# Attention scores of ten head pairs as three fp32r products of high and low parts, in place of plain fp32 products

## The chip, the cores and the metric

One Trainium2 chip, 8 cores. Each core works on 2 of the 16 batches, with no exchange between cores. The metric is the device time in microseconds of the slowest core for one launch; lower is better.

## The reference, cut to what matters

Inputs are x (16, 512, 128), the attention weights (3, 16 heads, 64, 128) and (128, 1024), and the weights of a mixture of eight experts. The block is: half a mixture step, attention, half a mixture step, each after a layer norm and added to x.

```python
qkv = einsum('bsm,qhdm->bqhsd', norm(x), W_qkv)
Q, K = rotate_first_32_columns(qkv[:, :2])       # cos and sin tables
scores = einsum('bhqd,bhkd->bhqk', Q, K)         # causal, / sqrt(64)
out = softmax(scores) @ V                        # then W_o, added to x
x + 0.5 * sum over the top 2 of 8 experts of p_e * (norm(x) @ Wi[e] @ Wo[e])
```

## The kernel before, in words

Each engine has its own program, written out by hand, with semaphores between them. After a prologue (expert products, the first mixture step of batch 0, the first projections) the body runs 16 **turns**, one for each pair of heads: turn n deals with pair n = 8 b + p, where b is the batch of the core and p the pair in it. Turn 0 is written differently from the rest ("not started"); in turns 14 and 15 there is no pair left to project. The epilogue holds the last mixture step.

In a turn TensorE does, in this order (`body`, lines 630 to 659): `scores` of unit 0, the transposes of unit 2 of the pair before (`turn_probs`), the projection of Q for pair n+2, `scores` of unit 1, the projection of K for pair n+2, `weigh_values` of pair n-1, the transposes of unit 0, `spread_den`, `scores` of unit 2, and the transposes of unit 1, one head at a time; between them stand extras from a table (V values, expert products Y, output projections O, and T and L, the transposes and logits of a norm). A pair's causal scores lie in four row blocks i of 128 queries by (i+1)*128 keys. Unit 0 is block 3 (512 columns), unit 1 is blocks 2 and 0 (384 and 128), unit 2 is block 1 (256). Each block is one product for each of the two heads (line 498): the head's 64 rows of `rot`, 128 queries stationary, the keys moving, in plain fp32. The two heads lie in the upper and lower 64 partitions and go to two different banks. Five banks turn over among the units; a unit's banks come free when ScalarE has copied out the transposed probabilities of an earlier unit (lines 488 to 491).

ScalarE in a turn (`body`, lines 815 to 839): `copy_pt` of unit 2 of the pair before, `exps` of unit 0, extras, `exps` of unit 1 (line 752), `copy_pt` of unit 0 (line 764), `copy_r` (line 774), the first head's `copy_pt` of unit 1, `exps` of unit 2, extras (V copies, line 742), the second head's `copy_pt` of unit 1.

VectorE in a turn (`body`, lines 1203 to 1234): `maxima` of unit 0 (line 1097), `rotate` of Q for pair n+2 (lines 1056 and 1057), `maxima` of unit 1, `rotate` of K, places "b", "c", "d" for work of its own from the table VECTOR, `maxima` of unit 2, `normalise` (line 1122), `invert` (lines 1107 and 1110) and further extras (line 1013 weighs experts). VECTOR puts the norm of batch 1 or of the second mixture step and the gates into turns with p = 0, 1, 2, 4, 5: in turns 2 and 13 the gates (lines 975 to 997) stand at "b", in turn 5 the statistics of the attention norm, in turn 9 the subtraction of the mean (line 912).

GpSimd finishes the rotation (`sum_rotated`): a product (line 1264) and a sum (line 1270) for Q and the same for K, each 128x512 with both inputs in SBUF. The sum raises `qk_sum`, on which the scores of that pair wait (line 487). It also adds up the experts' parts (lines 1284 to 1294).

Elsewhere the kernel already has products in three passes of high and low parts (`split_product`, lines 384 to 388, and `project`, lines 474 to 478): high and low are fp32r tiles, made by a ScalarE copy (rounding) and a VectorE subtraction (what the rounding left), as `xT_hi` and `xT_lo` in lines 690 to 692 and 932.

Of the kernel before, what the change touches and what calls it, by code (L numbers as in the profile page):

```python
# [5 lines left out]
F32 = mybir.dt.float32  # L6
F32R = mybir.dt.float32r
# [5 lines left out]
P = 128  # L13
# [35 lines left out]
TAIL_TILES = (2, 3)  # L49

EXTRAS = {
# [136 lines left out]
def build(nc, x, w_qkv, w_o, w_r, w_i, w_out, cos_q, sin_q, cos_k, sin_k, ident_d, rank_d, mask_d, out):  # L191
    outer = ExitStack()
    with outer:
# [23 lines left out]
        with ExitStack() as st:  # L217
            def asb(name, shape, dt=F32):
                return sb(name, shape, dt, st)

            def asem(name):
                return sem(name, st)
# [42 lines left out]
            V = asb("V", [P, QT, H * DK])  # L265
            rot = asb("rot", [P, 3, 4, S])
            zeros = asb("zeros", [P, S], F32R)

            probs = asb("probs", [P, 2, PROB_COLS])
            probsT = asb("probsT", [P, 2, QT, S])  # L270
# [52 lines left out]
                asem(n) for n in ("scores_ready", "max_done", "exp_done", "pt_ready", "pt_copied"))  # L323
            pv_ready, inv_done, wide_done, o_done = (
                asem(n) for n in ("pv_ready", "inv_done", "wide_done", "o_done"))
            O_BANK = 7
            tokens = x.rearrange("b (t p) d -> p (b t) d", p=P)
            FIRST_ROTATED = [(0, 2), (0, 0), (1, 2), (1, 0)]
# [20 lines left out]
            def unit_no(pair, u, a):  # L349
                return pair * 6 + 2 * u + a  # L350
# [21 lines left out]
            with nc.Block() as block:  # L372

                @block.tensor
                def _(pe):
# [105 lines left out]
                    def scores(b, p, u):  # L481


                        pair, r = pair_no(b, 0, p), pair_no(b, 0, p) % 3
                        if u == 0:

                            pe.wait_ge(qk_sum, 2 * pair + 2)
                        taken_before = unit_no(pair, u, 1) - len(UNIT_BANKS)
                        if taken_before >= 0:

                            pe.wait_ge(pt_copied, taken_before + 1)
                        if pair == 0 and u == 2:

                            pe.wait_ge(shared_read_dve, shared.read["dve"]("K", 0, 0, 1))
                        for i in UNITS[u]:
                            at, n, q = SCORE_AT[i], (i + 1) * P, slice(i * P, (i + 1) * P)
                            for a in range(2):
                                mm = pe.matmul(unit_bank(pair, u, a)[:, at:at + n], rot[OWN[a], r, 0, q], rot[OWN[a], r, 2, 0:n],  # L498
                                               start=(i == UNITS[u][0]), stop=(i == UNITS[u][-1]), skip_group_check=True)
                                if i == UNITS[u][-1]:  # L500
                                    mm.then_inc(scores_ready, 1)

                    def turn_probs(b, sh, p, u, heads=(0, 1)):

# [174 lines left out]
                def _(act):  # L679
# [64 lines left out]
                    def exps(b, p, u):  # L744

                        pair = pair_no(b, 0, p)
                        for a in range(2):
# [5 lines left out]
                                                    bias=negmax[:, a, i:i + 1], accum_out=den[:, p % 2, i, a:a + 1])  # L753
                            ex.then_inc(exp_done, 1)

                    def copy_pt(b, sh, p, u, heads=(0, 1)):

                        pair = pair_no(b, sh, p)
                        for a in heads:

                            act.wait_ge(pt_ready, unit_no(pair, u, a) + 1)
                            for i in UNITS[u]:
                                of = unit_bank(pair, u, a)[:, SCORE_AT[i]:SCORE_AT[i] + (i + 1) * P]
                                cp = act.activation(probsT[:, a, 0:i + 1, i * P:(i + 1) * P],  # L764
                                                    of.rearrange("p (j c) -> p j c", c=P), ACT.Copy)
                            cp.then_inc(pt_copied, 1)
# [48 lines left out]
                    def body(b, first, last):  # L815
                        for p in range(NPAIR):
                            sh, pp = before(p)
                            nsh, pn = after(p, 1)
                            started = not (first and p == 0)

                            if started:
                                copy_pt(b, sh, pp, 2)
                            route_exps(b, p, "mid", first, last)
                            exps(b, p, 0)
                            run(extras(p, "mid", first, last), b, first)
                            if started:
                                exps(b, p, 1)
                                copy_pt(b, 0, p, 0)
                            else:
                                copy_pt(b, 0, p, 0)  # L830
                                exps(b, p, 1)
                            if started:
                                copy_r(b, sh, pp, first and p == 1)
                            run(extras(p, "post", first, last), b, first)
                            copy_pt(b, 0, p, 1, (0,))
                            exps(b, p, 2)
                            run(extras(p, "end", first, last), b, first)
                            copy_pt(b, 0, p, 1, (1,))
                            run(extras(p, "late", first, last), b, first)
# [16 lines left out]
                def _(dve):  # L856
# [194 lines left out]
                    def rotate(b, sh, p, n):  # L1051
# [4 lines left out]
                        dve.tensor_tensor(rot[:, r, n, :], o, tables[:, n, :], ALU.mult)  # L1056
                        dve.stream_shuffle(rot[:, r, n + 1, :], o, mask=swap).then_inc(shared_read_dve, 1)  # L1057

                    def first_pair():

                        swap = [(i + ROPE // 2) % ROPE for i in range(ROPE)]
                        bank = {"K": bank_of("K", 0, 0, 0)}
                        dve.tensor_tensor(rot[:, 0, 3, :], bank["K"], tables[:, 3, :], ALU.mult).then_inc(first_sin, 1)
                        dve.tensor_tensor(rot[:, 0, 2, :], bank["K"], tables[:, 2, :], ALU.mult).then_inc(shared_read_dve, 1)
                        bank["Q"] = bank_of("Q", 0, 0, 0)

                        dve.wait_ge(first_sin, 1)
                        dve.stream_shuffle(rot[:, 0, 3, :], rot[:, 0, 3, :], mask=swap).then_inc(first_turned, 1)

                        dve.wait_ge(first_raw, 1)  # L1070
                        dve.tensor_tensor(rot[:, 0, 1, :], bank["Q"], tables[:, 1, :], ALU.mult).then_inc(shared_read_dve, 1)

                        dve.wait_ge(shared_read_dve, shared.read["dve"]("Q", 0, 0, 0))
                        dve.stream_shuffle(rot[:, 0, 1, :], rot[:, 0, 1, :], mask=swap).then_inc(first_turned, 1)

                        dve.wait_ge(first_turned, 1)

                        dve.wait_ge(shared_read_dve, shared.read["dve"]("K", 0, 0, 0))
                        dve.tensor_tensor(rot[:, 0, 2, :], rot[:, 0, 2, :], rot[:, 0, 3, :], ALU.subtract).then_inc(qk_sum, 1)

                        dve.wait_ge(first_turned, 2)

                        dve.wait_ge(first_cos, 1)
                        dve.tensor_tensor(rot[:, 0, 0, :], rot[:, 0, 0, :], rot[:, 0, 1, :], ALU.subtract).then_inc(qk_sum, 1)
# [118 lines left out]
                    def body(b, first, last):  # L1203
                        for p in range(NPAIR):
                            sh, pp = before(p)
                            nsh, pn = after(p, 2)
                            started, more = not (first and p == 0), not (last and nsh)

                            maxima(b, p, 0)
                            own(b, p, "a", first, last)  # L1210
                            if not started:
                                rotate(0, 0, 1, 0)
                            elif more:
                                rotate(b, nsh, pn, 0)
                            run(extras(p, "mid", first, last), b)
                            maxima(b, p, 1)
                            if started and more:
                                rotate(b, nsh, pn, 2)
                            own(b, p, "b", first, last)
                            own(b, p, "c", first, last)  # L1220
                            own(b, p, "d", first, last)
                            maxima(b, p, 2)
                            run(extras(p, "post", first, last), b)
                            own(b, p, "n", first, last)
                            if started:
                                normalise(b, sh, pp, first)
                            run(extras(p, "end", first, last), b)
                            own(b, p, "e", first, last)
                            invert(b, 0, p)
                            if not started:  # L1230
                                rotate(b, nsh, pn, 0)
                                rotate(b, nsh, pn, 2)
                            own(b, p, "f", first, last)
                            run(extras(p, "late", first, last), b)
# [245 lines left out]
```

## Time and profile before

| | us |
|---|---|
| median of 3 runs | 257.07 |
| the 3 runs | 257.65, 257.07, 255.99 |
| the profiled execution, its own time | 256.27 |
| span of its slowest core (core 7), from the first to the last instruction | 254.5 |
| spans of the 8 cores | 252.7 to 254.5 |
| mean granted TensorE clock of the cores | 0.987 to 0.993 |

The trace is that of the profiled execution on core 7; times in rows are from the start of its span. The own time is 1.8 us longer than the span, which lies before and after it. On this core turn 0 begins at 34.2 us; turns 1 to 15 begin at 49.3, 61.4, 72.5, 87.5, 101.1, 112.7, 124.2, 136.1, 149.7, 162.2, 172.4, 184.0, 196.3, 206.8 and 218.0, and the epilogue runs from about 228 to 254.5. A row of the timeline gives start, duration, engine, line, operation, names, shapes, count, and in brackets the idle time before it and what ended it. PE is the TensorE matmul, PEld its weight load, DVE is VectorE, ACT is ScalarE, POOL is GpSimd. A plain fp32 product appears as two PE rows, an fp32r product as one.

### The profile page before, as it was taken

The numbers are of one execution on the slowest core, as the hardware profiler recorded it, in microseconds if no ns is written. First come the engines' busy times: TensorE is split into PE (matmuls) and PEld (weight loads), VectorE is DVE, ScalarE is ACT, GpSimd is POOL, SyncE is SP. The second block draws the span as 40 slices with busy tenths as digits, with TensorE's granted clock in tenths as the row PEclk, the third lists the DMA queues.
The fourth block names the chain that finished last, engine by engine and source line by source line (L and its number), as shares of the span: only waits on it lengthen the run. The fifth ranks groups of instructions, "written<-read, shape, count | busy, mean of one in ns | idle before, by whom it ended". The sixth has DMA issues, their size and how long they took to land.

```text
span 254.5 us, 4465 instructions; the slowest of 8 cores (252.7 to 254.5 us)
## 1 busy us (share of the span) xinstructions
PE 236.0 (93%) x1418; PEld 157.8 (62%) x1418; DVE 186.4 (73%) x629; ACT 158.5 (62%) x488; POOL 125.2 (49%) x124
## 2 busy tenths in 40 slices
PE   7899987799989999989999999999999999999980
PEld 6688755466555757555766675565758556667760
DVE  3497688776997886987766649778585995753596
ACT  2257238377748365677668676778766679682733
POOL 3035449594649767856280807263543340404854
PEclk9999999999999999999999999999999999999996
DMA  6990000000000000000000000000000000000011
GB/s 99 318 331 24 0 0 1 0 3 1 0 4 0 0 3 1 1 3 0 0 3 0 1 3 1 0 3 0 0 4 0 0 3 1 1 3 0 0 41 41
DMA packets 4326, 5.69 MB, mean 22 GB/s; under 512 B 592, under 2 KB 2896, under 8 KB 4176
## 3 DMA queue, kind: packets, MB, share of 16 engines
q1 hardware_dynamic: 3744, 5.22, 7.2%
q10 hardware_dynamic: 560, 0.20, 0.3%
q8 instruction: 11, 0.18, 0.3%
q14 instruction: 11, 0.09, 0.1%
HBM read 4.89 MB, written 0.52 MB: 21 GB/s over the span
## 4 chain that ended last, share of the span: by engine, by line
PE 78%; DVE 8%; ACT 6%; POOL 3%; DMA 2%; issue 2%; SPq 0%; DVEq 0%; POOLq 0%; ACTq 0%
PE banks L498 16%; PE banks L512 14%; PE banks L532 13%; PE banks L565 6%; PE banks L393 5%; PE banks L474 4%; PE banks L386 4%; PE banks L387 3%; PE banks L388 3%; ACT probs L752 3%; PE banks L478 3%; PE banks L475 3%; DMA probsT<-in_L_ffn_Wo_dram 2%; PE banks L545 2%; ACT probsT L764 2%
## 5 line engine op out<-in xcount | busy, mean ns | idle before, releaser
L752 ACT ACTIVATE probs<-probs,negmax 128x512 f32<-128x512 f32 (+3 forms) x128 | 70.6, 556 | 24.3 <-DVE negmax L1097 24.3
L1097 DVE CUSTOM_DVE_ANT_0 probs<-banks,causal 128x512 f32<-128x512 f32 (+3 forms) x128 | 56.0, 485 | 31.0 <-PE banks L498 30.8
L764 ACT ACTIVATE probsT<-banks 128x512 f32<-128x512 f32 (+3 forms) x128 | 48.6, 435 | 31.3 <-PE banks L512 31.0
L1264 POOL TENSOR_TENSOR rot<-rot,tables 128x512 f32<-128x512 f32 x30 | 38.8, 1293 | 59.4 <-DVE rot L1057 58.2
L512 PEld LDWEIGHTS banks<-ident,probs 128*128 128x128 f32 x320 | 34.9, 141 | 29.5 <-ACT probs L752 14.1
L498 PE MATMUL banks<-rot 64*128 64x512 f32 (+3 forms) x256 | 47.2, 468 | 1.7 <-ACT probsT L764 1.7
L512 PE MATMUL banks<-ident,probs 128*128 128x128 f32 x320 | 46.5, 280 | 0.0
L1270 POOL TENSOR_TENSOR rot<-rot 128x512 f32<-128x512 f32 x30 | 38.4, 1281 | 2.4
L532 PE MATMUL banks<-probsT,V 128*64 128x128 f32 (+3 forms) x256 | 38.2, 439 | 0.4 <-ACT probsT L764 0.4
L498 PEld LDWEIGHTS banks<-rot 64*128 64x128 f32 x256 | 20.8, 185 | 18.4 <-ACT probsT L764 8.7
L752 ACT ACTIVATION_READ_ACCUMULATOR probs<-probs,negmax 128x1 f32 x128 | 24.6, 192 | 0.0
L532 PEld LDWEIGHTS banks<-probsT,V 128*64 128x64 f32 x256 | 15.9, 136 | 13.7 <-issue 10.1
L393 PE MATMUL banks<-zeros 128*128 128x512 f32 x82 | 22.5, 420 | 1.3 <-POOL zeros L1340 1.3
L1284 POOL TENSOR_TENSOR Z<-Z 128x512 f32<-128x512 f32 x8 | 10.5, 1318 | 25.8 <-DVE Z L1013 25.6
L1057 DVE STREAM_SHUFFLE rot<-banks 128x512 f32<-128x512 f32 x30 | 22.1, 736 | 0.0
L1056 DVE TENSOR_TENSOR rot<-banks,tables 128x512 f32<-128x512 f32 x30 | 20.6, 686 | 0.5 <-PE banks L478 0.5
L393 PEld LDWEIGHTS banks<-zeros 128*128 128x128 f32 x82 | 16.2, 203 | 4.8 <-POOL zeros L1340 1.3
L474 PE MATMUL banks<-xT_hi,W_hi 128*128 128x512 f32 x32 | 15.2, 475 | 0.9 <-issue 0.9
L565 PE MATMUL banks<-WoT,OT 128*128 128x128 f32 x128 | 15.7, 276 | 0.0
L565 PEld LDWEIGHTS banks<-WoT,OT 128*128 128x128 f32 x128 | 15.1, 192 | 1.0 <-issue 0.8
L386 PE MATMUL banks<-M_hi,xT_hi 128*128 128x512 f32 x32 | 13.7, 428 | 0.4 <-DVE xT_lo L932 0.4
L1335 POOL TENSOR_TENSOR W_lo<-wn,W_hi 128x512 fp32r<-128x512 f32 x6 | 7.7, 1288 | 10.6 <-DVE gate L997 8.9
(103 smaller groups left out, 340.6 us busy)
## 6 DMA issues: line engine op xcount, KB each, us to landing
wn<-in_L_attn_W_qkv_dram SPq DMA_DIRECT2D x1, 1024.0 KB, 7.9
probsT<-in_L_ffn_Wi_dram SPq DMA_DIRECT2D x2, 256.0 KB, 5.1
probsT<-in_L_ffn_Wo_dram SPq DMA_DIRECT2D x2, 256.0 KB, 5.6
wn<-in_L_attn_W_qkv_dram SPq DMA_DIRECT2D x1, 512.0 KB, 10.4
WoT<-in_L_attn_W_o_dram SPq DMA_DIRECT2D x1, 512.0 KB, 11.0
tables<-in_cos_q_dram SPq DMA_DIRECT2D x1, 256.0 KB, 8.2
tables<-in_sin_q_dram SPq DMA_DIRECT2D x1, 256.0 KB, 8.6
tables<-in_cos_k_dram SPq DMA_DIRECT2D x1, 256.0 KB, 8.7
```

The lines of the kernel that those rows point to most:

```text
L386: pe.matmul(o, l_hi, r_hi, start=True, stop=False)
L393: pe.matmul(o, zeros[:, 0:P], zeros[:, :], start=True, stop=True)
L474: pe.matmul(o, W_hi[:, w, cols], xT_hi[""][:, :], start=True, stop=False)
L498: mm = pe.matmul(unit_bank(pair, u, a)[:, at:at + n], rot[OWN[a], r, 0, q], rot[OWN[a], r, 2, 0:n], start=(i == UNITS[u][0]), stop=(i == U ...
L512: mm = pe.transpose(unit_bank(pair, u, a)[:, to:to + P], probs[:, a, at:at + P], ident[:, :])
L532: mm = pe.matmul(banks[a * DK:(a + 1) * DK, O_BANK, j * P:S], V[:, j, hd * DK:(hd + 1) * DK], probsT[:, a, j, j * P:S], start=(j == QT - 1 ...
L565: mm = pe.matmul(o[:, i * P:(i + 1) * P], OT[:, p, i * P:(i + 1) * P], WoT[:, p, :], start=(p == pairs[0] and (i == 0 or last and i == QT ...
L752: ex = act.activation(probs[:, a, cols], probs[:, a, cols], ACT.Exp, scale=-1.0, bias=negmax[:, a, i:i + 1], accum_out=den[:, p % 2, i, a: ...
L764: cp = act.activation(probsT[:, a, 0:i + 1, i * P:(i + 1) * P], of.rearrange("p (j c) -> p j c", c=P), ACT.Copy)
L1097: mx = dve.tensor_tensor_reduce(probs[:, a, cols], unit_bank(pair, u, a)[:, at:at + (i + 1) * P], causal[:, S - (i + 1) * P:S], -1.0, 3e38 ...
L1264: pool.tensor_tensor(rot[:, r, n + 1, :], rot[:, r, n + 1, :], tables[:, n + 1, :], ALU.mult).then_inc(sin_done, 1)
L1270: pool.tensor_tensor(rot[:, r, n, :], rot[:, r, n, :], rot[:, r, n + 1, :], ALU.add).then_inc(qk_sum, 1)
```

## The change

Ten pairs (2, 4, 5, 7, 8, 9, 10, 12, 13 and 15) get their scores as three fp32r products: high by high, high by low, low by high. Pairs 0, 1, 3, 6, 11 and 14 keep the plain fp32 products. For a chosen pair k, ScalarE rounds Q and K together (128x1024) into `qk_hi` in turn k-1, after `exps` of unit 0; it waits for `qk_sum` of pair k and for the scores of pair k-2, whose parts used the same buffer. VectorE writes `qk_lo` (128x1024, both inputs in SBUF) in turn k-1, after place "b" and ahead of "c", "d" and `maxima` of unit 2; it waits for the rounding. TensorE waits for `parts_low` instead of `qk_sum` before the pair's unit 0. The turns that get the two new instructions are 1, 3, 4, 6, 7, 8, 9, 11, 12 and 14.

```diff
+SPLIT_PAIRS = [k for k in range(2, B * NPAIR) if (k - 1) % NPAIR not in (2, 5)]
...
+            qk_hi = asb("qk_hi", [P, 2, 2, S], F32R)
+            qk_lo = asb("qk_lo", [P, 2, 2, S], F32R)
...
+            parts_high, parts_low = asem("parts_high"), asem("parts_low")
...
-                        if u == 0:
+                        if u == 0 and pair not in SPLIT_PAIRS:
                             pe.wait_ge(qk_sum, 2 * pair + 2)
+                        elif u == 0:
+                            pe.wait_ge(parts_low, SPLIT_PAIRS.index(pair) + 1)
...
-                            for a in range(2):
-                                mm = pe.matmul(unit_bank(pair, u, a)[:, at:at + n], rot[OWN[a], r, 0, q], rot[OWN[a], r, 2, 0:n],
-                                               start=(i == UNITS[u][0]), stop=(i == UNITS[u][-1]), skip_group_check=True)
...
+                            hi, lo = qk_hi[:, pair % 2], qk_lo[:, pair % 2]
+                            passes = [(hi, hi), (hi, lo), (lo, hi)] if pair in SPLIT_PAIRS else [None]
+                            for n_, parts in enumerate(passes):
+                                for a in range(2):
+                                    if pair in SPLIT_PAIRS:
+                                        left, right = parts[0][OWN[a], 0, q], parts[1][OWN[a], 1, 0:n]
+                                    else:
+                                        left, right = rot[OWN[a], r, 0, q], rot[OWN[a], r, 2, 0:n]
+                                    ends = i == UNITS[u][-1] and n_ == len(passes) - 1
+                                    mm = pe.matmul(unit_bank(pair, u, a)[:, at:at + n], left, right,
+                                                   start=(i == UNITS[u][0] and n_ == 0), stop=ends, skip_group_check=True)
...
+                    def high_qk(b, sh, p):
+                        k, r = pair_no(b, sh, p), pair_no(b, sh, p) % 3
+                        if k not in SPLIT_PAIRS:
+                            return
+                        act.wait_ge(qk_sum, 2 * k + 2)
+                        if k - 2 in SPLIT_PAIRS:
+                            act.wait_ge(scores_ready, unit_no(k - 2, 2, 1) + 1)
+                        act.activation(qk_hi[:, k % 2, :, :], rot[:, r, 0:3:2, :], ACT.Copy).then_inc(parts_high, 1)
...
                             exps(b, p, 0)
+                            if started and not (last and nsh):
+                                high_qk(b, nsh, pn)
...
+                    def low_qk(b, sh, p):
+                        k, r = pair_no(b, sh, p), pair_no(b, sh, p) % 3
+                        if k not in SPLIT_PAIRS:
+                            return
+                        dve.wait_ge(parts_high, SPLIT_PAIRS.index(k) + 1)
+                        dve.tensor_tensor(qk_lo[:, k % 2, :, :], rot[:, r, 0:3:2, :], qk_hi[:, k % 2, :, :].bitcast(F32),
+                                          ALU.subtract).then_inc(parts_low, 1)
...
                             own(b, p, "b", first, last)
+                            sh1, p1 = after(p, 1)
+                            if started and not (last and sh1):
+                                low_qk(b, sh1, p1)
                             own(b, p, "c", first, last)
```

## Rows read from the trace of the kernel before

**Rows 1.** The page: busy time by engine, and the chain that ended last by engine.
```profile
PE 236.0 (93%) x1418; PEld 157.8 (62%) x1418; DVE 186.4 (73%) x629; ACT 158.5 (62%) x488; POOL 125.2 (49%) x124
...
PE 78%; DVE 8%; ACT 6%; POOL 3%; DMA 2%; issue 2%; SPq 0%; DVEq 0%; POOLq 0%; ACTq 0%
```

**Rows 2.** Timeline of PE in turn 7: the plain scores of units 0, 1 and 2.
```profile
124.19 1.13 PE L498 MATMUL banks<-rot 64*128 64x512 f32 x4
...
126.54 1.14 PE L498 MATMUL banks<-rot 64*128 64x384 f32 x8
...
132.27 0.70 PE L498 MATMUL banks<-rot 64*128 64x256 f32 x4
```

**Rows 3.** The same timeline: the first and last of five fp32r passes; eight transposes.
```profile
130.81 1.09 PE L512 MATMUL banks<-ident,probs 128*128 128x128 f32 x8
...
134.81 0.39 PE L387 MATMUL banks<-W_lo,xT_hi 128*128 128x512 f32 x1
...
135.75 0.40 PE L388 MATMUL banks<-W_hi,xT_lo 128*128 128x512 f32 x1
```

**Rows 4.** Groups by line and shape; columns: count, busy us, mean ns, idle before.
```profile
L764 ACT ACTIVATE probsT<-banks 128x512 f32<-128x512 f32 x32 | 17.3, 592 | 6.1 <-PE banks L512 5.9
L764 ACT ACTIVATE probsT<-banks 128x384 f32<-128x384 f32 x32 | 15.6, 489 | 7.9 <-PE banks L512 7.9
L1122 DVE TENSOR_TENSOR OT<-banks,R 128x512 f32<-128x512 f32 x15 | 10.2, 683 | 0.0
L932 DVE TENSOR_TENSOR xT_lo<-xT_full,xT_hi 128x512 fp32r<-128x512 f32 x4 | 3.0, 749 | 2.5 <-ACT xT_hi L690 2.5
L690 ACT ACTIVATE xT_hi<-xT_full 128x512 fp32r<-128x512 f32 x4 | 2.5, 630 | 4.5 <-DVE xT_full L925 4.5
L1132 DVE TENSOR_TENSOR OT<-banks,R 128x256 f32<-128x256 f32 x2 | 0.8, 419 | 3.1 <-PE banks L532 3.1
```

**Rows 5.** Timeline of turn 7: where ScalarE and VectorE stand idle.
```profile
128.69 0.62 ACT L752 ACTIVATE probs<-probs,negmax 128x384 f32<-128x384 f32 x1 [0.91 <-DVE negmax L1097]
...
131.50 1.09 ACT L764 ACTIVATE probsT<-banks 128x512 f32<-128x512 f32 x2 [0.73 <-PE banks L512]
...
133.00 0.42 DVE L1097 CUSTOM_DVE_ANT_0 probs<-banks,causal 128x256 f32<-128x256 f32 x1 [2.39 <-PE banks L498]
```

**Rows 6.** Timeline of DVE in turn 2: a gate instruction of 32 columns.
```profile
68.40 1.30 DVE L984 TENSOR_TENSOR taken<-rank,rank_table 128x32 f32<-128x32 f32 x1
```

**Rows 7.** Timeline of POOL in turns 2, 7 and 9.
```profile
68.38 1.26 POOL L1264 TENSOR_TENSOR rot<-rot,tables 128x512 f32<-128x512 f32 x1
...
129.50 1.28 POOL L1270 TENSOR_TENSOR rot<-rot 128x512 f32<-128x512 f32 x1
130.86 1.27 POOL L1264 TENSOR_TENSOR rot<-rot,tables 128x512 f32<-128x512 f32 x1
...
159.13 1.34 POOL L1270 TENSOR_TENSOR rot<-rot 128x512 f32<-128x512 f32 x1
```

**Rows 8.** Timeline of turn 3 (DVE, PE) and turn 5 (PE).
```profile
74.50 1.28 DVE L1013 TENSOR_TENSOR Z<-banks,gate 128x512 f32<-128x512 f32 x2
...
75.28 0.47 PE L474 MATMUL banks<-xT_hi,W_hi 128*128 128x512 f32 x1 [0.91 <-issue]
...
111.75 1.01 PE L406 MATMUL banks<-ident,xn 128*128 128x128 f32 x4 [0.85 <-DVE xn L918]
```

**Rows 9.** Timeline of turn 9: DVE, ACT, PE.
```profile
157.37 1.96 DVE L912 TENSOR_SCALAR xn<-X,meanvar 128x128 f32<-128x128 f32 x4
...
160.03 0.51 ACT L752 ACTIVATE probs<-probs,negmax 128x256 f32<-128x256 f32 x1
...
161.66 0.66 PE L406 MATMUL banks<-ident,xn 128*128 128x128 f32 x4 [0.37 <-ACT V L742]
```

**Rows 10.** Timeline of turn 14: ACT, PE.
```profile
213.21 1.06 ACT L764 ACTIVATE probsT<-banks 128x512 f32<-128x512 f32 x2
...
213.84 0.70 PE L498 MATMUL banks<-rot 64*128 64x256 f32 x4 [0.19 <-ACT probsT L764]
```

More of the change, by code:

```diff
@@ L496, in scores @@
                             at, n, q = SCORE_AT[i], (i + 1) * P, slice(i * P, (i + 1) * P)
-                            for a in range(2):
-                                mm = pe.matmul(unit_bank(pair, u, a)[:, at:at + n], rot[OWN[a], r, 0, q], rot[OWN[a], r, 2, 0:n],
-                                               start=(i == UNITS[u][0]), stop=(i == UNITS[u][-1]), skip_group_check=True)
-                                if i == UNITS[u][-1]:
-                                    mm.then_inc(scores_ready, 1)
+                            hi, lo = qk_hi[:, pair % 2], qk_lo[:, pair % 2]
[9 more added lines that the diff above has]
+                                                   start=(i == UNITS[u][0] and n_ == 0), stop=ends, skip_group_check=True)
+                                    if ends:
+                                        mm.then_inc(scores_ready, 1)
                     def turn_probs(b, sh, p, u, heads=(0, 1)):
```

## The prediction

> **What bounds the kernel now.** First read the page: TensorE is busy for 93% of the span and carries 78% of the chain that ended last [rows 1]. So time on TensorE counts, and an instruction on another engine counts only where it makes TensorE wait. Then follow one ordinary turn in the timeline, turn 7, engine by engine. TensorE goes from one group of products to the next with no idle time. ScalarE stands idle twice between `exps` of unit 0 and the copies of unit 0, for 0.91 us until VectorE has the maxima and for 0.73 us until TensorE has the transposes; VectorE stands idle for 2.39 us ahead of `maxima` of unit 2 [rows 5]. The new ScalarE and VectorE work falls into just these holes. The last look is for turns where TensorE does wait, as those say what is lost or what costs: turns 3 and 5 [rows 8], turn 9 [rows 9] and turn 14 [rows 10].
>
> **The products, step by step.** In plain fp32 unit 0 (512 columns) takes 1.13 us with both heads, unit 2 (256 columns) 0.70 [rows 2]. Their difference, 0.43 us for 256 columns, is 1.68 ns a column; the rest, 0.27 us, is a fixed part that the change leaves alone. Unit 0 so streams for 0.86 us, and as it has four records in 1.13 us, the two heads must run side by side. An fp32r pass of 512 columns costs (135.75 - 134.81) / 4 = 0.235 us [rows 3], 0.46 ns a column. No row has an fp32r product of 64 rows; I take it that the two heads still run side by side, since they lie where the plain ones lie. A pass of 128 columns is limited by its weight load: eight transposes of that size take 1.09 us with the end of the last [rows 3], 0.14 each at most and nearer 0.12. Then three passes cost:
> - unit 0: 3 x 0.235 = 0.70, against 0.86: 0.16 saved.
> - unit 1 (384 and 128 columns): 3 x 0.18 = 0.53 and 3 x 0.12 = 0.36, less some 0.09 because the first small load hides behind the pass before and nothing loads behind the last: 0.80 against 0.86, 0.06 saved.
> - unit 2: 3 x 0.12 = 0.36, against 0.43, nearly 0.08 saved with the last load away.
>
> Together 0.30 us for a pair. From below, with 0.14 for a small pass and no hiding, units 1 and 2 lose 0.08 and the pair saves 0.08; from above, by columns alone, 1280 x (1.68 - 3 x 0.46) = 0.38. I take 0.30, as a row of transposes is the nearest thing to small passes with a load each.
>
> **The rounding on ScalarE.** A Copy of 512 columns from SBUF into fp32r takes 0.63 us; a column costs (592 - 489) / 128 = 0.80 ns [rows 4]. 1024 columns: 0.63 + 0.41 = 1.04, say 1.06 us (from above two copies, 1.26; from below 0.63). In turn 7 ScalarE is free at 128.69 - 0.91 = 127.78 and would go on at 128.84: `exps` of unit 1 starts 0.15 us later, and the 0.73 us ahead of the copies take that up. It waits for `qk_sum`, behind it stand `exps` of unit 1; the sums of pair k are made a turn earlier, only those of pair 2 end in turn 1 itself, with the same 0.73 us as cover. If the cover is gone, TensorE waits for the copies ahead of `scores` of unit 2, up to 1.06 us a turn.
>
> **The subtraction on VectorE.** The same subtraction with 512 columns takes 0.75 us; a column costs (683 - 419) / 256 = 1.03 ns [rows 4]; 1024 columns: 0.75 + 0.53 = 1.28 us (from above 1.50, from below 0.75). In turn 7 it would start at 133.00 - 2.39 = 130.61, well after the rounding. But it has two SBUF inputs, as have all of GpSimd's instructions, and in turn 2 such a VectorE instruction, of only 32 columns, took 1.30 us, from 68.40 to the end of a GpSimd product that began at 68.38 [rows 6, 7]. So one of the two engines waits for the other. In turn 7 GpSimd's sum runs from 129.50 to 130.78 and its next product begins at 130.86 [rows 7]: VectorE waits for 0.17 us, is the one that waits when the sum ends, and runs to 132.06, ahead of 133.00. GpSimd then comes 1.2 us later, and nobody needs its sum before the turn after next. I count 0 in turns 1, 4, 6, 7, 8, 11 and 12; in turn 3, too, where it ends late but TensorE needs nothing at once.
>
> The Trainium skill, page "SBUF — State Buffer", section "Who interferes with whom", says that a VectorE instruction with two SBUF inputs contends with a GpSimd one that reads SBUF, and that whoever issues first has the port pair for the whole instruction. By that rule the two rows agree to 20 ns, and it is the rule that speaks against this change; if the engines merely shared, the wait in turn 9 below would shrink and the sum would be the 256.4 of the first rival.
>
> **Where the saving is lost.** In turns 2 and 13 the gates keep VectorE late: in turn 3 TensorE stands for 0.91 us ahead of Q, whose bank VectorE frees while it weighs experts from 74.50 [rows 8]. What pairs 2 and 13 save only lengthens such a wait: 0. In turn 5 TensorE waits 0.85 us for the norm [rows 8], which follows from `maxima` of unit 0 on; only unit 0's 0.16 comes through. In turn 10 the chain from turn 9 leads; I count unit 2 alone, 0.08. Turns 4, 7, 8, 12 and 15 give the full 0.30: 1.50. In sum 1.74 us saved.
>
> **Where it costs.** Turn 14: the copies of unit 0 begin at 213.21 with no idle time on ScalarE ahead of them, straight after six `exps`, and TensorE waits for them (0.19 us) ahead of unit 2 [rows 10]. The rounding stands among those `exps`: 1.06 us, all of it on the path. Turn 9: VectorE is at work on the norm (157.37 to 159.33) right up to `maxima` of unit 2, so there is no hole [rows 9]. GpSimd asks for its sum at 159.13, while VectorE's last instruction runs, and takes 1.34 us [rows 7], so I take it that GpSimd comes first. All being 0.16 earlier, its sum ends at 160.31, the subtraction at 161.59, and the first maximum of unit 2 at 162.0. `exps` of unit 2, which began at 160.03, begin 2.0 us later; behind them stands the V copy on which TensorE's transposes of the norm wait (161.66, already after 0.37 us) [rows 9]. They come 2.0 us later, and the turn after hangs on them: 2.0.
>
> **The sum**, against the profiled execution's own 256.27: - 1.74 + 1.06 + 2.0 = + 1.3, so 257.6 us. That execution lies 0.8 below the median of the runs, and the runs scatter by 1.7; I leave the forecast on its scale and let the range take this.
>
> **The rivals.**
> - VectorE comes first in turn 9. Then the subtraction runs from 159.17 to 160.45 and `exps` begin at 160.9, 0.85 late. 256.27 - 1.74 + 1.06 + 0.85 = 256.4. For it: VectorE's instructions follow each other closely. Against it: GpSimd was already waiting.
> - The new work hides everywhere and all pairs give their saving: 256.27 - 10 x 0.30 = 253.3. For it: the holes of turn 7. Against it: turns 9 and 14 have none.
> - The two heads' fp32r passes run one after the other, and the change does not make the scores shorter. Per pair three more streams, 1280 x 3 x 0.46 ns = 1.77, less 0.30: + 1.47 us; over the eight or nine pairs where TensorE leads 12.5, with the 3.06 of turns 9 and 14: 272. It decides from the first chosen pair. Against it: the plain products of the same rows run side by side. For it: no row shows fp32r in half the array.
> - GpSimd gets in first in every turn, so that the subtraction waits for the product and the sum of K. In turn 7 it would end at about 130.86 + 1.27 + 0.08 + 1.28 + 1.28 = 134.8, and the first maximum at 135.2; in turn 9 the same `exps` begin 10.3 us after the turn, which here is 134.5. It decides from 134.5 on, with 0.7 late at most, 0.35 in the middle, in eight turns: 257.6 + 2.8 = 260.4. Against it: the gap of 80 ns between GpSimd's instructions, in which VectorE stood waiting.
>
> **How the numbers follow.** This kernel's runs tell about 1% (2.6 us) from no change. Forecast 0.40; VectorE first 0.20; everything hides 0.16; GpSimd first everywhere 0.16; heads one after the other 0.08. The first two are within 1%: 0.60; faster 0.16; slower 0.16 + 0.08 = 0.24. The range, 253.8 to 260.6, holds the first two, most of the fourth and, with a saving short of full, half of the third.
>
> **What would show it.** In the profile after: scores of a chosen pair as twelve records in unit 1 and six in units 0 and 2, unit 0 near 0.97 us for 1.13, with both heads' records a few ns apart; a rounding near 1.06 us in ScalarE's hole; a subtraction of 1.3 us, of 1.5 with its wait in turn 7 and of over 2.5 in turn 9; a TensorE wait of over 2 us ahead of the transposes of the norm in turn 9 and of some 1.2 us ahead of unit 2 in turn 14; turns 7, 8 and 12 shorter by 0.3. Turn 7 longer than before, or unit 0 over 1.13 us, would make the prediction wrong; so would turns 9 and 14 without their waits.

## The result, and the profile after

The change makes the kernel slower: 260.83 us in the median against 257.06, ratio 1.015 with a 95% interval of 1.0123 to 1.0178. One of its four runs, of 278.7 us, had one die at a lower clock throughout, and the ratios here and below leave such runs out (the median of the other three is 260.70). The profiled execution took 259.68 us, 1.8 us more than its slowest span, as before. The forecast, on the scale of the profiled execution before (256.27), was 257.6, so + 1.3 where + 3.4 was measured; the median lies just above the upper end of the range, 260.6.

The first thing to see is that the cores no longer agree. These are two lines of the view of all cores of the changed kernel (span, mean granted clock of TensorE):

```profile
core 6: 254.4 us, clock 0.996
core 7: 257.9 us, clock 0.976
```

Before, the eight spans lay between 252.7 and 254.5 us; now between 254.4 and 257.9, and the cores with the longest spans have the lowest clock. The page of the changed kernel, taken on core 7, shows TensorE a little less busy, the others busier, and the chain moved towards VectorE and GpSimd [rows 1]:

```profile
PE 237.0 (92%) x1498; PEld 165.8 (64%) x1498; DVE 201.7 (78%) x639; ACT 168.2 (65%) x498; POOL 132.3 (51%) x124
...
PE 69%; DVE 12%; ACT 6%; POOL 6%; issue 3%; DMA 3%; SPq 0%; DVEq 0%; POOLq 0%; ACTq 0%
```

A turn runs from one start of the scores of unit 0 to the next. Worked out from those starts in the timelines of cores 6 and 7, in us (turns not listed are within 0.04 of before on both):

| turn | before, core 6 | after, core 6 | after, core 7 |
|---|---|---|---|
| 2, 3 | 11.13, 13.66 | 10.83, 14.12 | 10.83, 14.12 |
| 4, 5 | 13.64, 11.58 | 13.35, 11.79 | 13.35, 11.80 |
| 6 | 11.52 | 11.51 | 13.05 |
| 7, 8 | 11.88, 13.66 | 11.57, 13.34 | 11.57, 13.35 |
| 9, 10 | 12.53, 10.21 | 14.27, 10.09 | 14.60, 11.09 |
| 12, 13, 14 | 12.36, 10.43, 11.22 | 12.05, 10.13, 12.56 | 12.05, 10.13, 12.55 |
| 15 and the tail | 36.47 | 36.16 | 36.21 |

Core 6 loses 1.6 us in all. Core 7 loses a further 2.9 in turns 6, 9 and 10. (Its turn 3 was 14.94 before, 1.3 longer than core 6's, which the last section takes up, so its span grows by 3.4 only.)

The scores themselves came out as the rows of before let one work out. The timeline of PE in turn 7, core 7, after [rows 2]:

```profile
124.81 0.50 PE L515 MATMUL banks<-qk_hi 64*128 64x512 f32 x2
125.14 0.40 PE L515 MATMUL banks<-qk_lo,qk_hi 64*128 64x512 f32 x2
125.38 0.39 PE L515 MATMUL banks<-qk_hi,qk_lo 64*128 64x512 f32 x2
...
126.99 0.45 PE L515 MATMUL banks<-qk_hi 64*128 64x384 f32 x2
...
127.80 0.28 PE L515 MATMUL banks<-qk_hi,qk_lo 64*128 64x128 f32 x2
...
132.66 0.39 PE L515 MATMUL banks<-qk_hi 64*128 64x256 f32 x2
...
133.00 0.28 PE L515 MATMUL banks<-qk_hi,qk_lo 64*128 64x256 f32 x2
```

Each pass holds both heads (x2 in the time of one), so they do run side by side. From the first start to the last end unit 0 takes 0.96 us (before 1.13), unit 1 1.09 (1.14), unit 2 0.62 (0.70): 0.30 saved. The new work, by groups (behind the first bar, busy us and mean ns of one), and the subtraction of turn 7, in the timeline of core 7:

```profile
L1099 DVE TENSOR_TENSOR qk_lo<-rot,qk_hi 128x1024 fp32r<-128x1024 f32 x10 | 15.9, 1587 | 0.5 <-ACT qk_hi L784 0.5
...
L784 ACT ACTIVATE qk_hi<-rot 128x1024 fp32r<-128x1024 f32 x10 | 10.5, 1050 | 0.1
...
130.96 1.37 DVE L1099 TENSOR_TENSOR qk_lo<-rot,qk_hi 128x1024 fp32r<-128x1024 f32 x1
```

Turn 9, in the timeline of core 7, after [rows 9, and the last of rows 7]:

```profile
159.00 1.35 POOL L1316 TENSOR_TENSOR rot<-rot 128x512 f32<-128x512 f32 x1
...
159.12 2.31 DVE L1099 TENSOR_TENSOR qk_lo<-rot,qk_hi 128x1024 fp32r<-128x1024 f32 x1
...
161.80 0.51 ACT L769 ACTIVATE probs<-probs,negmax 128x256 f32<-128x256 f32 x1 [1.90 <-DVE negmax L1140]
...
163.43 0.97 PE L412 MATMUL banks<-ident,xn 128*128 128x128 f32 x4 [2.39 <-ACT V L759]
...
164.92 0.63 PE L515 MATMUL banks<-qk_lo,qk_hi 64*128 64x512 f32 x2
```

Read from the top: GpSimd's sum goes first, the subtraction takes 2.31 us with its wait, the `exps` of unit 2 start late, and TensorE stands for 2.39 us ahead of the norm's transposes. The last line is what no step of the prediction has: the same fp32r pass that took 0.40 us in turn 7 takes 0.63 in turn 10. The table by stretches (length, then busy time and count of PE, PEld, DVE, ACT, POOL, then the granted clock; the last two numbers are the DMA's) shows why. Turns 6, 9 and 10 of core 7, after:

```profile
111.76:124.81 13.05, 13.05 (x80) 8.47 (x80) 9.78 (x30) 9.49 (x27) 5.98 (x4) 0.87 0.00 0
...
149.73:164.33 14.60, 11.85 (x82) 7.88 (x81) 12.63 (x42) 10.32 (x29) 6.28 (x5) 0.98 0.00 1
164.33:175.42 11.09, 10.69 (x71) 7.24 (x71) 7.95 (x25) 7.33 (x22) 5.11 (x4) 0.88 0.01 1
```

and of core 6, after, where the clock stays whole:

```profile
111.24:122.75 11.51, 11.51 (x79) 7.62 (x79) 9.61 (x30) 9.44 (x27) 5.98 (x4) 1.00 0.00 0
...
147.66:161.94 14.28, 11.54 (x82) 7.74 (x81) 12.64 (x42) 10.00 (x29) 6.27 (x5) 1.00 0.00 1
161.94:172.02 10.08, 9.56 (x71) 6.36 (x71) 7.87 (x25) 7.43 (x22) 4.96 (x4) 1.00 0.01 2
```

The work in these turns is the same on both. On core 7 the clock falls to the lower of the two levels, 1.2 for 2.4 GHz, 1.6 us after the end of TensorE's wait in turn 5 and 0.2 us after that in turn 9. The first stretch costs 1.5 us in turn 6; the second costs 1.3, of which 0.3 lie still in turn 9 and 1.0 in turn 10. Five cores of eight have it in turn 10, two in turn 6; before, none had it between turn 0 and the tail. The metric is the slowest core, so one core with the stretch is enough.

The other waits, core 7, after, in turns 5 and 14 [rows 8, 10]:

```profile
110.81 1.02 PE L412 MATMUL banks<-ident,xn 128*128 128x128 f32 x4 [1.37 <-DVE xn L950]
...
214.00 1.04 ACT L784 ACTIVATE qk_hi<-rot 128x1024 fp32r<-128x1024 f32 x1
...
217.54 0.70 PE L515 MATMUL banks<-rot 64*128 64x256 f32 x4 [1.14 <-ACT probsT L794]
```

In turn 14 the rounding stands ahead of the four `exps` of unit 1, and TensorE's wait ahead of unit 2 goes from 0.19 to 1.14 us. In turn 5 the wait for the norm grew from 0.85 to 1.37.

### The profile page after: what moved, and what is told of

It reads as the page before. It is cut to its first block, busy times and chain, and to the rows that moved or that the text cites. A ratio compares the mean times of both kernels' runs of the same rounds, so it can differ in the third digit from the quotient of the medians.

```text
span 257.9 us, 4651 instructions; the slowest of 8 cores (254.4 to 257.9 us)
## 1 busy us (share of the span) xinstructions
PE 237.0 (92%) x1498; PEld 165.8 (64%) x1498; DVE 201.7 (78%) x639; ACT 168.2 (65%) x498; POOL 132.3 (51%) x124
## 4 chain that ended last, share of the span: by engine, by line
PE 69%; DVE 12%; ACT 6%; POOL 6%; issue 3%; DMA 3%; SPq 0%; DVEq 0%; POOLq 0%; ACTq 0%
PE banks L515 13%; PE banks L529 12%; PE banks L549 11%; PE banks L582 6%; PE banks L399 5%; PE banks L392 3%; PE banks L480 3%; ACT probs L769 3%; PE banks L393 3%; PE banks L394 3%; DMA probsT<-in_L_ffn_Wo_dram 3%; DVE probs L1140 2%; PE banks L484 2%; PE banks L481 2%; PE banks L562 2%
## 5 line engine op out<-in xcount | busy, mean ns | idle before, releaser
L1310 POOL TENSOR_TENSOR rot<-rot,tables 128x512 f32<-128x512 f32 x30 | 44.8, 1495 | 58.5 <-DVE rot L1089 57.3
L529 PEld LDWEIGHTS banks<-ident,probs 128*128 128x128 f32 x320 | 35.5, 143 | 25.0 <-issue 12.3
L529 PE MATMUL banks<-ident,probs 128*128 128x128 f32 x320 | 47.5, 284 | 0.1
L549 PEld LDWEIGHTS banks<-probsT,V 128*64 128x64 f32 x256 | 15.9, 136 | 13.7 <-issue 10.1
L399 PE MATMUL banks<-zeros 128*128 128x512 f32 x82 | 23.3, 432 | 1.3 <-POOL zeros L1386 1.3
L399 PEld LDWEIGHTS banks<-zeros 128*128 128x128 f32 x82 | 16.8, 210 | 5.1 <-POOL zeros L1386 1.3
L515 PE MATMUL banks<-rot 64*128 64x512 f32 (+3 forms) x96 | 18.0, 476 | 2.2 <-ACT probsT L794 2.2
L515 PE MATMUL banks<-qk_hi 64*128 64x512 f32 (+3 forms) x80 | 15.8, 391 | 0.6 <-ACT probsT L794 0.6
L1099 DVE TENSOR_TENSOR qk_lo<-rot,qk_hi 128x1024 fp32r<-128x1024 f32 x10 | 15.9, 1587 | 0.5 <-ACT qk_hi L784 0.5
```

The costliest lines, as they stand in the source:

```text
L399: pe.matmul(o, zeros[:, 0:P], zeros[:, :], start=True, stop=True)
L515: mm = pe.matmul(unit_bank(pair, u, a)[:, at:at + n], left, right, start=(i == UNITS[u][0] and n_ == 0), stop=ends, skip_group_check=True)
L529: mm = pe.transpose(unit_bank(pair, u, a)[:, to:to + P], probs[:, a, at:at + P], ident[:, :])
L549: mm = pe.matmul(banks[a * DK:(a + 1) * DK, O_BANK, j * P:S], V[:, j, hd * DK:(hd + 1) * DK], probsT[:, a, j, j * P:S], start=(j == QT - 1 ...
L1310: pool.tensor_tensor(rot[:, r, n + 1, :], rot[:, r, n + 1, :], tables[:, n + 1, :], ALU.mult).then_inc(sin_done, 1)
```

## The experiments

The theory: the products save what was worked out; the new work costs in turns 9, 14 and 5; and on some cores TensorE's clock falls after the long waits. The rivals: the fp32r products themselves pull the clock down; or the new work costs a little in every turn. All runs were compared with the kernel before on the same chip, whose median there was 256.11 us for the first four and 256.31 for the last four.

**The new work without the new products.**

```diff
-                            passes = [(hi, hi), (hi, lo), (lo, hi)] if pair in SPLIT_PAIRS else [None]
+                            passes = [None]
...
-                                    if pair in SPLIT_PAIRS:
+                                    if parts:
```

> Rounding and subtraction are made for all ten pairs, but every score is the plain fp32 product; the parts are not used. My theory (the new VectorE and ScalarE work costs in turns 9, 14 and 5, and a wait of over 1 us then halves TensorE's granted clock for a few us): turn 9 longer by 2.0 us, turn 14 by 1.1, turn 5 by 0.2 to 0.4, turns 7, 8 and 12 unchanged, on every core; a stretch at clock 0.5 in turn 10 on some cores, which adds 1.0 to 1.3 us there. Sum 3.3 to 3.5 on an undisturbed core, some 4.6 on the slowest: about 261. Rival 1 (the fp32r score products themselves pull the clock down): no clock drop, about 260. Rival 2 (the work costs a little in every turn): turns 7, 8 and 12 longer too.

Measured: 261.27 us, ratio 1.0195 (1.0162 to 1.0228). Turn 9 took 14.42 us on seven cores (12.53 before: + 1.9), turn 14 12.16 on most (+ 0.94), turn 5 11.69 (+ 0.1), turns 7, 8 and 12 were 11.88, 13.66 and 12.36, as before. Four cores had the stretch at the lower clock in turn 10. Core 0, turns 7 and 10:

```profile
124.37:136.25 11.88, 11.88 (x73) 7.38 (x72) 8.72 (x27) 8.84 (x27) 5.99 (x4) 1.00 0.01 1
...
164.34:176.14 11.80, 11.40 (x64) 6.52 (x63) 7.95 (x25) 7.64 (x22) 5.12 (x4) 0.86 0.01 1
```

There is not one fp32r score product here, and the clock falls all the same, so rival 1 falls; turn 7 holds the rounding and the subtraction at no cost, so rival 2 falls.

**The new products without the new work.** Only pair 2's parts are made, and all ten pairs use them; the last edit below is made in both `high_qk` and `low_qk`.

```diff
-                            pe.wait_ge(parts_low, SPLIT_PAIRS.index(pair) + 1)
+                            pe.wait_ge(qk_sum, 2 * pair + 2)
+                            pe.wait_ge(parts_low, 1)
...
-                            hi, lo = qk_hi[:, pair % 2], qk_lo[:, pair % 2]
+                            hi, lo = qk_hi[:, 0], qk_lo[:, 0]
...
-                        if k not in SPLIT_PAIRS:
+                        if k != SPLIT_PAIRS[0]:
```

> The ten pairs keep their three fp32r passes, but the parts are made once, from pair 2, and used for all ten, so that nine roundings and nine subtractions are left out. My theory: every chosen pair saves 0.3 us where TensorE leads (turns 4, 7, 8, 12, 15, also 13), 0.16 in turn 5; turns 9 and 14 without their waits; the clock stays whole up to the tail. 1.9 us faster, about 255.1. Rival 1 (the fp32r score products pull the clock down): stretches at clock 0.5 or 0.81 in turns 6 to 10 as in the changed kernel, and about 257 to 259.

Measured: 254.66 us, ratio 0.9944 (0.9923 to 0.9964), 1.45 us faster. Turns 4, 7, 8 and 12 are shorter by 0.3, turn 5 by 0.17, turn 9 by 0.25, and no core drops its clock ahead of the tail. Pairs 2 and 13 save 0.3 each in their own turns, and turns 3 and 14 give back 0.46 and 0.38. On core 6 the span from turn 2 to the end is 1.87 us shorter, as much as was expected. The gain of the slowest core is 0.4 short of that; five cores have a longer turn 3 here, as core 7 alone had before (last section), which would lengthen the slowest core, but no run here separates this.

**Zeros in the waits.** The changed kernel; `turn` is told the turn's number.

```diff
+                    WARM_IN_TURN = {5: 4, 9: 9}
-                    def turn(w, b, sh, warm=0):
+                    def turn(w, b, sh, warm=0, n=None):
+                        if n in WARM_IN_TURN:
+                            pe.wait_ge(pt_copied, unit_no(n, 0, 1) + 1)
+                            keep_warm(unit_bank(n + 1, 0, 0), WARM_IN_TURN[n])
...
```

> The changed kernel, with 4 and 9 products of zeros on TensorE ahead of the norm's transposes in turns 5 and 9, where it waits; they write a score bank that is free. My theory (the waits of 1.4 and 2.4 us themselves stay, but the clock falls because TensorE stands still in them): turns 5 and 9 as long as in the changed kernel (11.8 and 14.3 us), turns 6 and 10 at 11.5 and 10.1 on all cores, no stretch at clock 0.5 ahead of the tail; slowest core 1.6 us above the kernel before, 258.0 to 258.7. Rival (the clock falls for another reason): as the changed kernel, 260.8.

Measured: 258.40 us, ratio 1.0096 (1.0061 to 1.0131). Core 7, turns 5, 6, 9 and 10:

```profile
100.62:112.47 11.85, 11.35 (x79) 7.53 (x78) 11.42 (x41) 8.01 (x25) 9.09 (x9) 1.00 0.01 2
112.47:123.99 11.52, 11.52 (x80) 7.63 (x80) 9.62 (x30) 9.45 (x27) 5.97 (x4) 1.00 0.00 0
148.90:163.18 14.28, 13.59 (x90) 9.43 (x90) 12.63 (x42) 10.00 (x29) 6.27 (x5) 1.00 0.01 2
163.18:173.26 10.08, 9.56 (x71) 6.36 (x71) 7.87 (x25) 7.43 (x22) 4.96 (x4) 1.00 0.00 0
```

Turns 5 and 9 are as long as in the changed kernel, so the products of zeros move nothing; but turns 6 and 10 are 11.5 and 10.1 us on all eight cores of the profiled execution. So for turn 9 it is the standing still, not the schedule, that brings the clock down: with the same wait left empty it fell on 15 of 24 cores (the changed kernel, the run without the products and the run without pair 5 below), with the wait filled on none of eight. For turn 5 the same is likely but not shown by this run alone, as there the clock fell on only 5 of 24 cores with the wait left empty (last section). The Trainium skill, page "TensorE: Matmul & The Clock Gate", Part 1, says that the slow level is the default and that activity releases it; these rows agree. The ratio goes from 1.015 to 1.0096, which would make the clock's share of the loss about a third; that share is rough, as the two intervals overlap and four cores have the longer turn 3 here, against one in the changed kernel.

**Pairs 10 and 15 back in plain fp32.**

```diff
-SPLIT_PAIRS = [k for k in range(2, B * NPAIR) if (k - 1) % NPAIR not in (2, 5)]
+SPLIT_PAIRS = [2, 4, 5, 7, 8, 9, 12, 13]
```

> The changed kernel with pairs 10 and 15 back in plain fp32, so that turns 9 and 14 have no rounding and no subtraction. My theory: turn 9 back to 12.3 us, turn 14 to 11.2, turn 10 at 10.2 with whole clock; from turns 2 to 15 a gain of some 1.0 us on an undisturbed core; turn 5 still waits 1.4 us for the norm, so on a core or two turn 6 may be longer by 1.5 us at clock 0.5: 256.0 if none, up to 257.5. Rival 2 (the work costs a little in every turn): 259 or more.

Measured: 256.11 us, ratio 1.0008 (0.9981 to 1.0034). Turn 9 is 12.27 us, turn 10 10.20 and at whole clock, turn 14 11.58: not 11.2, as it gives pair 13's saving back. One core of eight had turn 6 at 13.1 us with a clock of 0.87, the rest at 11.5. Two pairs of ten thus carry nearly all of the loss.

**The same two pairs in fp32r, their work in other places.** Both subtractions move behind the normalisation; of the two roundings only that of pair 15 moves, behind the copy of R.

```diff
+LATE_HIGH, LATE_LOW = (15,), (10, 15)
...
                                 copy_r(b, sh, pp, first and p == 1)
+                                if not (last and nsh):
+                                    high_qk(b, nsh, pn, True)
...
                                 normalise(b, sh, pp, first)
+                                if not (last and sh1):
+                                    low_qk(b, sh1, p1, True)
```

> All ten pairs as in the changed kernel, but in turns 9 and 14 the subtraction stands after the normalisation, and in turn 14 the rounding stands after the copy of R. My theory (in turn 9 the cost is only that the subtraction and GpSimd's sum stand ahead of the maxima of unit 2; in turn 14 only that the rounding stands ahead of the exps of unit 1): turn 9 back from 14.3 to 12.3 us, turn 10 at 10.1 with whole clock on all cores, turn 14 from 12.55 to 11.6; on an undisturbed core 1.3 us faster than before, 254.8; up to 256.3 if a core drops its clock in turn 6 after the wait of turn 5. Rival (the work costs wherever it stands, since VectorE or ScalarE are full in these turns): 258 or more.

Measured: 256.43 us, ratio 0.9982 (0.9956 to 1.0008). Turn 9 is 12.27 us, turn 10 10.09 on all cores, turn 14 11.6 on six cores and 11.9 on two: all ten pairs, and the costs of turns 9 and 14 are gone. So it was the place, not the amount of work. The rest of the gain is lost where it was expected: two cores had turn 6 at 13.1 us, after turn 5's wait.

**Pair 5 back in plain fp32.**

```diff
+SPLIT_PAIRS = [2, 4, 7, 8, 9, 10, 12, 13, 15]
```

> The changed kernel with pair 5 alone back in plain fp32, so that turn 4 has no subtraction. My theory (in turn 4 the subtraction holds GpSimd up by a little over 1 us, its adding up of experts runs into turn 5, and the sum that VectorE's norm waits out ends later): turn 5 at 11.6 instead of 11.8 us, TensorE's wait in it at 0.85 to 1.0 instead of 1.37, turn 6 at 11.5 with whole clock on all cores; turns 9 and 10 as in the changed kernel, with the clock at 0.5 on some cores: about 259.5. Rival (turn 5 is longer because pair 5's own scores are done sooner, and the wait only grows by that): turn 5 at 11.8 less nothing, and the drop in turn 6 on some cores remains.

Measured: 259.34 us, ratio 1.0126 (1.009 to 1.0162). Turns 5 and 6 of core 7:

```profile
98.84:110.43 11.59, 10.75 (x68) 6.35 (x67) 10.31 (x40) 7.89 (x25) 9.05 (x9) 1.00 0.01 2
110.43:121.94 11.51, 11.51 (x80) 7.62 (x79) 9.61 (x30) 9.44 (x27) 5.97 (x4) 1.00 0.00 0
```

Both are as in the kernel before on all eight cores, while six cores still drop the clock in turn 10 (and one, core 4, also in turn 3, which takes 16.94 us there after VectorE has lost the port to GpSimd, last section). Turn 5 needs both parts of pair 5's change to become so long: with neither it takes 11.59 us, with the products alone 11.41, with the new work alone 11.69, with both 11.80, and TensorE's wait is 0.84, 0.99, 0.94 and some 1.4 us.

**Seven pairs, and five.** The first has the late places of the run above, the second the places of the change.

```diff
+SPLIT_PAIRS = [4, 7, 8, 9, 10, 12, 15]
...
+SPLIT_PAIRS = [4, 7, 8, 9, 12]
```

> As the run with late places, but only for pairs 4, 7, 8, 9, 10, 12 and 15: pairs 2 and 13, whose saving is given back in the next turn, and pair 5, whose subtraction in turn 4 makes GpSimd late for the norm of turn 5, are back in plain fp32. My theory: turn 3 longer by 0.1, turn 5 as in the kernel before (11.6), no drop of the clock ahead of the tail on any core, turns 4, 7, 8, 12 and 15 shorter by 0.3, turn 9 by 0.25, turn 10 by 0.1: 1.7 us faster, ratio 0.993. Rival (the saving of TensorE is given back somewhere in any case): ratio 1.000.

> The changed kernel with only pairs 4, 7, 8, 9 and 12 in fp32r, all places as in the change. My theory: turn 3 longer by 0.1, turns 4, 7, 8 and 12 shorter by 0.3, turn 9 by 0.25, all others as before, whole clock ahead of the tail: 1.3 us faster, ratio 0.995. Rival: ratio 1.000.

Measured: seven pairs 254.45 us, ratio 0.9924 (0.9896 to 0.9952); five pairs 255.07, ratio 0.9955 (0.9937 to 0.9973). Both beat the kernel before, by 0.8% and 0.4%. No core of either has a stretch at the lower clock ahead of the tail. One thing came out otherwise: turn 3 is not longer by 0.1 but 13.66 us, as before, on the cores that win the port there (last section). In turn 9 of the seven pairs, core 2, the subtraction comes after the maxima and the normalisation, meets no GpSimd instruction, and takes 1.21 us for 2.31:

```profile
156.09 0.41 DVE L1143 CUSTOM_DVE_ANT_0 probs<-banks,causal 128x256 f32<-128x256 f32 x1
...
157.38 1.21 DVE L1102 TENSOR_TENSOR qk_lo<-rot,qk_hi 128x1024 fp32r<-128x1024 f32 x1
```

## Why the prediction was wrong, by its own steps

**Held.** The saving of a pair: 0.30 worked out, 0.31 to 0.32 measured in turns 7, 8 and 12. The rounding: 1.06 against 1.05 us. The subtraction: 1.28 against 1.21 where it meets nobody, 1.37 with its wait in turn 7, and no cost there, nor in turns 1, 6, 8, 11 and 12. Turn 14: 1.06 on the path, 0.94 to 0.98 measured once pair 13's part is taken off. Turn 9: GpSimd first, as was taken; `exps` later and TensorE standing for over 2 us.

**The step that failed** is the end of "Where it costs", where the wait of turn 9 was priced at its own length, 2.0, and nothing was set down for what comes after a wait. Its own length is about right: turn 9 is 1.74 longer on core 6, with pair 9's saving in it. But on five cores TensorE then ran at the lower clock for a while, and there the sum was short by 1.3 us, on the two cores with the stretch in turn 6 too by 2.9. The trace of before had whole clock from the start of turn 0 to the tail on core 7, where TensorE's longest wait in turns 1 to 15 was 0.91 us; a step that adds a wait of over 2 us goes beyond what that trace could vouch for, and needed a term for it.

**A second step failed: "nobody needs its sum before the turn after next".** These are VectorE and GpSimd of core 7, from turn 4 into turn 5 (which begins at 99.95), after:

```profile
93.34 2.13 DVE L1099 TENSOR_TENSOR qk_lo<-rot,qk_hi 128x1024 fp32r<-128x1024 f32 x1
...
94.47 1.59 POOL L1333 TENSOR_TENSOR Z<-Z 128x256 f32<-128x256 f32 x1
...
98.59 1.27 POOL L1316 TENSOR_TENSOR rot<-rot 128x512 f32<-128x512 f32 x1
...
99.04 1.10 DVE L1153 COPY inv_wide<-inv_den 128x512 f32<-128x512 f32 x1
...
100.88 1.29 POOL L1330 TENSOR_TENSOR Z<-Z 128x512 f32<-128x512 f32 x1 [1.03 <-DVE Z L1045]
...
109.28 2.17 DVE L950 TENSOR_SCALAR xn<-X,meanvar,rstd 128x128 f32<-128x128 f32 x4
...
109.32 1.26 POOL L1316 TENSOR_TENSOR rot<-rot 128x512 f32<-128x512 f32 x1
```

In turn 4 the subtraction holds GpSimd up: an adding of experts takes 1.59 us, where it took 0.73 before. GpSimd's sum of K at the end of the turn is then later, and VectorE's copy in `invert` meets it and takes 1.10 us for 0.43. The weighing of experts behind that copy slides into turn 5, so GpSimd's adding there, which waits for it, begins 0.93 us into the turn instead of 0.27. Its last sum in turn 5 so ends later, and VectorE's norm, which meets it, takes 2.17 us for 1.77. Instead of 0.16 saved, turn 5 came out 0.2 longer, and its wait of 1.37 us is the one after which the clock fell in turn 6 on two cores. The run without pair 5 shows that all this comes with pair 5. This is the rule of the Trainium skill's page "SBUF — State Buffer", section "Who interferes with whom", that the shared port pair is an exclusive lock; the lengths above agree with it, and each engine that is blocked passes its delay on.

**Smaller misses.** Pairs 2 and 13 were put at nothing; turns 2 and 3 together are 0.16 longer, turns 13 and 14 of the run of the products alone 0.06 to 0.09 on five cores, 0.36 on three. The 0.91 us of turn 3, read as the place where pair 2's saving disappears, was that of core 7 alone; on the other seven cores the turn took 13.66 us. There is a wait there all the same, 0.23 us in the changed kernel.

**The sum again.** On core 6, where the clock stays whole, the span grows by 1.6 us, where + 1.3 was worked out. That they lie so near is partly luck: turn 5 came out 0.37 worse than forecast and turns 2 and 3 together 0.16 worse, while turns 9 and 10 came out 0.3 better. Core 7, on which the forecast was worked out, adds 2.9 for the clock and gets 1.3 back in turn 3, so its span grows by 3.4; without that the forecast would have missed by more. Of the rivals, the one with the two heads one after the other and the one with GpSimd first in every turn are both refuted by turn 7 (x2 in the time of one pass, and a subtraction of 1.37 us), the one with VectorE first in turn 9 by the order there, 159.00 before 159.12, and the one in which everything hides by turns 9 and 14.

## What to carry to other kernels

Price a wait on TensorE twice: its length, and, where it is as long as or longer than the waits that the kernel already has, the time after it at half the clock; then ask how many cores it takes to make the slowest one slow. A piece of work that is free in most turns can cost all of the gain in two others, so check its place in each kind of turn, and move it or leave the turn out: the same ten pairs cost 1.5% in one place and nothing in another, and seven of them gave 0.76%. An engine with a lot of idle time is not free of deadlines: follow who waits for it one turn on.

## What had not been expected of the hardware

Who of VectorE and GpSimd gets the SBUF port that they share can hang on tens of ns, and the loser waits out a whole instruction. In the run of the products alone, core 0 began its gate instruction of 32 columns 10 ns after GpSimd's sum, and core 1 in the same 10 ns; the one took 1.32 us, the other 0.19. Core 0, VectorE and GpSimd:

```profile
69.07 1.32 DVE L1025 TENSOR_TENSOR chosen<-expo,taken 128x32 f32<-128x32 f32 x1
...
69.06 1.27 POOL L1317 TENSOR_TENSOR rot<-rot 128x512 f32<-128x512 f32 x1
```

Core 1:

```profile
69.79 0.19 DVE L1025 TENSOR_TENSOR chosen<-expo,taken 128x32 f32<-128x32 f32 x1
...
69.79 1.34 POOL L1317 TENSOR_TENSOR rot<-rot 128x512 f32<-128x512 f32 x1
```

Turn 3 is 1.3 us longer on the cores that lose: 15.4 for 14.1 in that run, 14.94 for 13.66 on core 7 before, 15.41 on core 1 of the changed kernel. In the ten profiled executions turn 3 is the longer one on 24 of 80 cores, and on just these the gate instruction took 1.3 us. It strikes none to five cores of eight, and the metric takes the worst.

In the changed kernel the clock fell after waits of 1.4 us on two cores of eight, and of 2.4 on five, on the others not, with the same program and nearly the same times. Counted over all profiled executions, with the filled waits left out: after turn 9's wait of 2.3 to 2.4 us on 15 of 24 cores, after turn 5's of 1.4 us on 5 of 24, after a wait of 0.91 us in turn 3 on 1 of 24 (the run without pair 5), after turn 14's of 1.1 us on none of 32, and after turn 5's of 0.8 to 1.0 us on none of 48. Each time it fell between 0.2 us before and 1.9 us after the end of the wait. What decides between the cores is not worked out here; it stays open.
